# A layer-normed feed-forward kernel: first half of x as f32 through SyncE's queue, and sums of the first layer moved

## The diff under test

The first half of x is loaded by SyncE as f32 into a buffer of its own, squared from there by ScalarE and made bf16 by VectorE for the matmuls; the small table of columns goes through ScalarE's queue. GpSimd begins the weights only when the second of the four pieces is there. The dummy matmuls at the start are 10 instead of 24. The input sums stand after the gates of chunks 3, 4 and 5, and the weight sums of row 4 ahead of chunk 7. The sums over the first layer's output are made for rows 12 to 13 and 14 to 15, instead of 12 to 14 and 15; and a product of sixteen matmuls waits for a sum just ahead of the first matmul that reads it.

```diff
-        def mm_group(bk, pairs, onto=False):
+        def mm_group(bk, pairs, onto=False, late_ops={}):
             for i, (lhs, rhs) in enumerate(pairs):
+                need(t, *late_ops.get(i, ()))
                 ii = t.matmul(p[bk], lhs, rhs, start=(not onto and i == 0), stop=(i == n - 1),
...
-        col_tok = d_col.inc(sy.dma_start(cols, colp), 16)
+        col_tok = d_col.inc(sc.dma_start(cols, colp), 16)
...
-        def input_sums(xnb, bl):
+        def input_sum(xnb, bl, i, xs, toks):
...
+            fn, x, y_ = ((v.tensor_add, b11, b22), (v.tensor_sub, b21, b11), (v.tensor_sub, b12, b22),
+                         (v.tensor_add, b21, b22), (v.tensor_add, b11, b12))[i]
+            toks.append(V(lambda: fn(out, x, y_)))
...
-                ops_ready["M2"] = [hv["11", i1]]
-                ops_ready["M5"] = [hv["22", i1]]
-                ops_ready["M1"] = [V(lambda: v.tensor_add(rows(bl["M1"]), rows(h["11"]), rows(h["22"])))]
...
+                for op, q in (("M2", "11"), ("M5", "22")):
+                    ops_ready[op] = {0: [hv[q, i1 - 1]], i1: [hv[q, i1]]}
...
+                    if i0 == 0:
+                        ops_ready[op] = {}
+                    ops_ready[op][i0] = [V(fn)]
...
                 for i in range(first):
                     c = ch[i] if i < len(ch) else chunk(i, 1)
                     gate(*c)
                     give_slot(key(i), c[5])
+                    for w in beside.get(i, ()):
+                        input_sum(xnb, bl, w, xs, xs_toks)
+                w12_weight_sums(s_, PLAIN[s_])
                 for i in range(first, 2 * PLAIN[s_]):
...
-                for i0, i1 in ((0, 3), (4, 7), (8, 11), (12, 14)):
+                for i0, i1 in ((0, 3), (4, 7), (8, 11), (12, 13)):
...
-                row_plain(7)
-                xs, xs_tok = input_sums(xnb, bl)
-                w12_weight_sums(s_, PLAIN[s_])
+                xs, xs_toks = {}, []
+                row_plain(7, {3: [0, 1], 4: [2, 3], 5: [4]})
...
-            sums(15, 15)
+            sums(14, 15)
...
-                need(t, slots[key(wq)][1], *ops_ready.get(op, ()))
+                need(t, slots[key(wq)][1])
                 return mm_group(bk, [(wtile(key(wq), k), kt(bl[op], k)) for k in range(16)],
-                                onto)
+                                onto, ops_ready.get(op, {}))
...
-        ln_load(0, 0, b_x)
+        xw = f32b(0)
+        for jj in range(4):
+            ln[0, "x", jj] = d_xf[jj].inc(
+                sy.dma_start(xw[:, 2 * jj:2 * jj + 2, :],
+                             xT[jj * 256:(jj + 1) * 256, 0:N].rearrange("(j p) c -> p j c", p=128)), 16)
+        need(g, ln[0, "x", 1])
         pump(3)
         ln_load(0, 1, b_x)
         pump()
...
-        for _ in range(24):
+        for _ in range(10):
             t.matmul(p[7], ones_d, eb[:, 0, :], start=True, stop=True)
         for jj in range(4):
-            ln_square(0, b_x, b_q, jj)
+            js = slice(2 * jj, 2 * jj + 2)
+            ln[0, "sq", jj] = S(lambda: sc.activation(wide(b_q)[:, js, 0:N], xw[:, js, :], AF.Square),
+                                ln[0, "x", jj])
+            ln[0, "cast", jj] = V(lambda: v.tensor_copy(wide(b_x)[:, js, 0:N], xw[:, js, :]),
+                                  ln[0, "x", jj])
             ln_stats(0, b_x, b_q, jj)
         ln_mean(0, *lnf[0:3])
-        ln_center(0, b_x, ft[0], 0)
+        ln_center(0, b_x, ft[0], 0, xw)
```

More of the change, by code:

```diff
@@ L234, in ln_stats @@
             bm, bv = ln[th, "banks"]
-            need(t, ln[th, "sq", jj])
+            need(t, ln[th, "sq", jj], ln.get((th, "cast", jj)))
             for j in (2 * jj, 2 * jj + 1):
@@ L260, in ln_rstd, with ln_center @@
             ln[th, "rstd"] = S(lambda: sc.activation(f2, f2, AF.Exp, scale=-0.5))
-        def ln_center(th, b, ft, jj):
+        def ln_center(th, b, ft, jj, src=None):
             f0 = ln[th, "f"][0]
             js, cs = slice(2 * jj, 2 * jj + 2), slice(th * N, (th + 1) * N)
-            V(lambda: v.tensor_sub(ft(jj), wide(b)[:, js, cs],
+            V(lambda: v.tensor_sub(ft(jj), wide(b)[:, js, cs] if src is None else src[:, js, :],
                                    f0.unsqueeze(1).broadcast_to([128, 2, N])))
@@ L287, in input_sums @@
             b21, b22 = xn[:, 4:8, 0:N], xn[:, 4:8, N:2 * N]
[L288 to L296, removed]
+            out = blk[:, bl["out11"] if i < 4 else bl["out22"],
+                      i % 4 * 2048:(i % 4 + 1) * 2048].rearrange("p (k c) -> p k c", k=4)
+            xs["M2"], xs["M5"] = b11, b22
+            xs[("M1", "M4", "M3", "M7", "M6")[i]] = out
+            fn, x, y_ = ((v.tensor_add, b11, b22), (v.tensor_sub, b21, b11), (v.tensor_sub, b12, b22),
+                         (v.tensor_add, b21, b22), (v.tensor_add, b11, b12))[i]
+            toks.append(V(lambda: fn(out, x, y_)))
         def w12_weight_sums(s_, r):
@@ L319, in sums @@
                 rows = lambda b: blk[:, b, i0 * N:(i1 + 1) * N]
-                ops_ready["M2"] = [hv["11", i1]]
-                ops_ready["M5"] = [hv["22", i1]]
-                ops_ready["M1"] = [V(lambda: v.tensor_add(rows(bl["M1"]), rows(h["11"]), rows(h["22"])))]
[L323 to L326, removed]
+                for op, q in (("M2", "11"), ("M5", "22")):
+                    ops_ready[op] = {0: [hv[q, i1 - 1]], i1: [hv[q, i1]]}
+                for op, fn in (
+                        ("M1", lambda: v.tensor_add(rows(bl["M1"]), rows(h["11"]), rows(h["22"]))),
+                        ("M4", lambda: v.tensor_sub(rows(bl["M4"]), rows(h["21"]), rows(h["11"]))),
+                        ("M3", lambda: v.tensor_sub(rows(bl["M3"]), rows(h["12"]), rows(h["22"]))),
+                        ("M7", lambda: v.tensor_add(rows(h["21"]), rows(h["21"]), rows(h["22"]))),
+                        ("M6", lambda: v.tensor_add(rows(h["12"]), rows(h["12"]), rows(h["11"])))):
+                    if i0 == 0:
+                        ops_ready[op] = {}
+                    ops_ready[op][i0] = [V(fn)]
             def silu(half, row, src, tok):
@@ L378, in head_chunks, with row_plain @@
                         for i in range(n)] if jj == 3 else None
-            def row_plain(first):
+            def row_plain(first, beside):
                 ch = head(chunk, head_chunks, gate)
@@ L456, in w12_stage @@
             if head:
-                row_plain(7)
-                xs, xs_tok = input_sums(xnb, bl)
-                w12_weight_sums(s_, PLAIN[s_])
-            else:
-                xs, xs_tok = xs
-            need(t, xs_tok)
+                xs, xs_toks = {}, []
+                row_plain(7, {3: [0, 1], 4: [2, 3], 5: [4]})
+            else:
+                xs, xs_toks = xs
+            need(t, *xs_toks)
             for r in range(PLAIN[s_], 16):
                 row(r)
-            sums(15, 15)
+            sums(14, 15)
         gate_free = {}
@@ L593, in sums_here @@
                 if r == 15:
-                    ops_ready["M3"] = [a, reload_tok["M3"]]
-                    ops_ready["M6"] = [c, reload_tok["M6"]]
+                    ops_ready["M3"] = {0: [reload_tok["M3"]], 14: [a]}
+                    ops_ready["M6"] = {0: [reload_tok["M6"]], 14: [c]}
             def emit(q, r, src, tok):
@@ L636, in edge_last @@
                 if u == 2:
-                    V(lambda: v.tensor_add(most(nb["M1"]), most(o11), most(o22)),
-                      m, o_tok["22", 14], o_tok["11", 14])
+                    end["s1"] = V(lambda: v.tensor_add(most(nb["M1"]), most(o11), most(o22)),
+                                  m, o_tok["22", 14], o_tok["11", 14])
                 elif u == 3:
-                    V(lambda: v.tensor_sub(most(nb["M4"]), most(o21), most(o11)),
-                      m, o_tok["21", 14])
+                    end["s4"] = V(lambda: v.tensor_sub(most(nb["M4"]), most(o21), most(o11)),
+                                  m, o_tok["21", 14])
                 elif u == 6:
[L643 to L649, removed]
+                    ops_ready["M2"] = {0: [o_tok["11", 14]], 15: [o_tok["11", 15]]}
+                    ops_ready["M5"] = {0: [o_tok["22", 14]], 15: [o_tok["22", 15]]}
+                    a = V(lambda: v.tensor_add(kt(nb["M1"], 15), kt(o11, 15), kt(o22, 15)),
+                          o_tok["11", 15], o_tok["22", 15])
+                    ops_ready["M1"] = {0: [end["s1"]], 15: [a]}
+                    a = V(lambda: v.tensor_sub(kt(nb["M4"], 15), kt(o21, 15), kt(o11, 15)),
+                          o_tok["21", 15])
+                    ops_ready["M4"] = {0: [end["s4"]], 15: [a]}
+                    ops_ready["M7"] = {0: [V(lambda: v.tensor_add(whole(o21), whole(o21), whole(o22)))]}
             for r in range(16):
@@ L678, in build_nc @@
             ln_square(1, b_x, b_q, jj)
-        ln_center(0, b_x, ft[0], 1)
+        ln_center(0, b_x, ft[0], 1, xw)
         ln_divide(0, b_xn, ft[0], 0)
@@ L686, in head0 @@
             head_chunks(3, 0, 0, bk)
-            ln_center(0, b_x, ft[0], 2)
```

(7 more changed lines are left out.)

## The program it belongs to

```python
xn = _layernorm(x)
feats   = exp(xis) / 32 * exp(xn @ (xis[:, None] * proj).T - 0.5 * |xn|^2 * xis**2)
weights = the same of input_weights
s = einsum('bsr,or->bso', feats, weights)
h = silu(xn @ w1.T * w1_s) * (xn @ w2.T * w2_s)        # 1024 -> 4096
h = gelu(h @ h1.T * h1_s)                              # 4096 -> 4096
h = gelu(h @ h2.T * h2_s)                              # 4096 -> 4096
return x + s * silu(h @ w3.T * w3_s)                   # 4096 -> 1024
```

## Baseline

| what | value |
|---|---|
| median of 3 runs | 2379.36 us (2378.3 to 2520.87) |
| profiled execution's own time | 2378.95 us |
| its span, slowest core | 2377.9 us |
| TensorE busy | 2332.0 us, 98% of the span |
| VectorE busy | 1170.8 us, 49% |
| ScalarE busy | 435.2 us, 18% |
| mean granted TensorE clock, all cores | 0.993 to 0.995 |
| granted clock at 0 to 15, 15 to 20, 20 to 25 us | 1.00, 0.71, 0.50 |
| granted clock at 80 to 90, 90 to 100, 100 to 120 us | 1.00, 0.61, 0.94 |

### Its profile

One profiled execution on the slowest core, in us unless ns is written; L12 is line 12 of the kernel. 1 busy time (PEld: TensorE's weight loads), 2 busy tenths in 40 slices (PEclk: granted clock), 3 DMA queues, 4 the chain that ended last, 5 costly groups with the idle time before them and its releaser, 6 DMA issues.

```text
span 2377.9 us, 30054 instructions; the slowest of 8 cores (2374.2 to 2377.9 us)
## 1 busy us (share of the span) xinstructions
PE 2332.0 (98%) x10744; PEld 1052.1 (44%) x10744; DVE 1170.8 (49%) x1394; ACT 435.2 (18%) x617; POOL 229.3 (10%) x393
## 2 busy tenths in 40 slices
PE   7899999999999999999999999999999999999998
PEld 3344444444444444444444444444444444444443
DVE  4577534343543434363564777443434644343465
ACT  3122111111111111111523222111111111111111
POOL 1000000000000100012040000000000000010000
PEclk9999999999999999999999999999999999999999
DMA  7555465656675655688732455456565756565598
GB/s 108 98 80 82 75 106 89 111 85 110 125 123 91 104 96 97 103 180 130 124 107 89 72 88 89 76 92 108 89 109 84 158 94 108 92 104 97 96 193 207
DMA packets 92306, 253.69 MB, mean 107 GB/s; under 512 B 9856, under 2 KB 28416, under 8 KB 91904
## 3 DMA queue, kind: packets, MB, share of 16 engines
q0 software_dynamic: 57168, 192.96, 52.2%
q1 hardware_dynamic: 34992, 58.81, 8.1%
HBM read 415.31 MB, written 29.36 MB: 187 GB/s over the span
## 4 chain that ended last, share of the span: by engine, by line
PE 92%; DVE 4%; DMA 2%; issue 1%; ACT 0%; DVEq 0%; POOL 0%; ACTq 0%; POOLq 0%
PE pb L158 91%; DMA wring<-w3p 1%; PE pb L373 1%; DVE blk L338 1%; DMA blk<-xT 0%; DVE blk L322 0%; DVE blk L326 0%; DVE blk L323 0%; DVE blk L325 0%; DVE blk L324 0%; PE pb L237 0%; PE pb L238 0%; DVE wring L478 0%; DVE blk L271 0%; DVE blk L265 0%
## 5 line engine op out<-in xcount | busy, mean ns | idle before, releaser
L158 PE MATMUL pb<-blk,wring 128*128 128x512 bf16 x9904 | 2145.3, 380 | 27.2 <-DVE blk L338 12.5
L158 PEld LDWEIGHTS pb<-blk,wring 128*128 128x128 bf16 x9904 | 969.1, 98 | 1203.1 <-issue 41.5
L478 DVE TENSOR_TENSOR wring<-wring 128x2048 bf16<-128x2048 bf16 x216 | 264.8, 1226 | 231.4 <-PE pb L158 178.4
L545 DVE TENSOR_TENSOR tmp<-pb,tmp 128x512 f32<-128x512 f32 x72 | 49.8, 692 | 365.5 <-PE pb L158 364.6
L485 DVE TENSOR_TENSOR wring<-wring 128x2048 bf16<-128x2048 bf16 x144 | 176.4, 1225 | 15.7 <-DVE wring L478 0.9
L601 ACT ACTIVATE blk<-tmp,cols 128x512 bf16<-128x512 f32 x128 | 92.4, 722 | 400.7 <-DVE tmp L545 227.9
L601 ACT ACTIVATE blk<-pb,cols 128x512 bf16<-128x512 f32 x64 | 44.0, 688 | 606.6 <-PE pb L158 606.6
L158 PE MATMUL pb<-blk 128*128 128x512 bf16 x640 | 138.6, 379 | 0.0
L187 POOL DMA_DIRECT2D wring<-h1p x128 | 68.0, 531 | 722.5 <-PE pb L158 721.8
L187 POOL DMA_DIRECT2D wring<-h2p x128 | 68.0, 531 | 705.6 <-PE pb L158 683.9
L523 DVE TENSOR_TENSOR tmp<-pb,tmp 128x512 f32<-128x512 f32 x72 | 49.8, 692 | 171.0 <-PE pb L158 170.1
(11 more groups left out here) (86 smaller groups left out, 646.6 us busy)
## 6 DMA issues: line engine op xcount, KB each, us to landing
wring<-h1p POOLq DMA_DIRECT2D x128, 512.0 KB, 7.5
wring<-h2p POOLq DMA_DIRECT2D x128, 512.0 KB, 7.6
wring<-w12p POOLq DMA_DIRECT2D x64, 512.0 KB, 8.8
wring<-w3p POOLq DMA_DIRECT2D x32, 512.0 KB, 10.3
blk<-xT SPq DMA_DIRECT2D x32, 256.0 KB, 6.9
y<-blk SPq DMA_DIRECT2D x32, 256.0 KB, 3.4
blk<-xT POOLq DMA_DIRECT2D x16, 256.0 KB, 21.2
s_hbm<-blk SPq DMA_DIRECT2D x16, 256.0 KB, 2.0
```

What stands on the lines that cost most here:

```text
L158: ii = t.matmul(p[bk], lhs, rhs, start=(not onto and i == 0), stop=(i == n - 1), skip_group_check=onto)
L478: tok = V(lambda: v.tensor_add(wring[:, so, :], wring[:, slots[ka][0], :], wring[:, slots[kb][0], :]), *toks, slots[ka][1], slots[kb][1])
L545: a = V(lambda: v.tensor_add(tb, p[bb], ta), m, vv, t_free.get(2 * par + 1))
```

## Measured

The edit saved 1.1% of the run time.

With the change the kernel takes 2351.78 us (2351.59 to 2351.99), against 2379.0 us before (with one run more than ahead of the prediction): a ratio of 0.9887 with a 95% interval from 0.9867 to 0.9906, 27.2 us less, inside the range forecast. One of the four runs before (2520.87 us) fell in a slow state of the chip, and the ratio leaves it out. The profiled execution took 2351.66 us; its slowest core has a span of 2350.6 us, and the granted clock is 0.996 to 0.998 on all cores, 0.993 to 0.995 before.

What follows compares the result with a forecast made beforehand. The prediction took TensorE, busy for 98% of the span, to bound the kernel, leaving its waits and the low clock after them to win. Its terms, 12.5 + 11 + 2.5 = 26 us, gave 2353 us, range 2345 to 2363.

Steps and rivals of the forecast that it cites:

- The input sums: Ahead of row 4, first layer: moving input and weight sums wins the 10.5 us wait and low clock behind it, 12.5 us.
- Between the layers: First layer to h1, two token blocks: late wait and regrouped sums win 5 to 6 us each, 11 us for two.
- the remaining wait: Between first layer and h1: about 1 us of wait was expected to stay, with the clock holding.
- The head: Kernel start: the last piece of x's first half, squared at 13.01 us, comes sooner, winning 2.5 us.
- starts sooner and alone: Kernel start: x's transfer is hardly shorter, but starts sooner and alone, with weights behind it; counted at 2.5 us.
- The sum: Whole kernel: 12.5 + 11 + 2.5 = 26 us won, so 2353 us.
- The way to a slower kernel: Kernel start: f32 pieces crowd until about 29 us, 16 us late; held-back weights and second half cost 15 more: 2384 us.

## Looking back

### Why the prediction was right, and where its terms were not

The main cause of the 27.2 us is that two kinds of VectorE work no longer stand between TensorE's matmuls. One is the row of input and weight sums ahead of row 4 of the first layer: moved by itself it took 12.6 us (8.1 to 17.4) off the time, and on the median core 11.7 us off the stretch before row 5. The other is the last row's product between the first layer and h1: on the median core the stretch with that passage became 7.8 us shorter in the first token block and 7.0 us in the second, 14.8 us together; with x loaded the old way it was 6.8 and 7.4 us, 14.2 us together. The new way of x, in the change's name, gave nothing measurable: alone it took 2381.6 us beside 2381.1, and in the rest of the change, with 24 dummy matmuls at the start either way, 2353.1 us with it and 2354.0 without.

**The input sums: right, and of the right size.** The prediction took all of the wait of 10.5 us and 2 us of low clock behind it, 12.5 us. The sums fit between the gates of the chunks, because VectorE had 2.7 us of idle time in each and two sums take 2.56 us. These are a gate before the change and two sums after it, on the slowest cores:

```profile
84.73 0.75 DVE L338 SCALAR_TENSOR_TENSOR blk<-pb,cols,stg 128x512 bf16<-128x512 f32 x1 [2.70 <-PE pb L158]
```

```profile
75.21 2.56 DVE L296 TENSOR_TENSOR blk<-blk 128x2048 bf16<-128x2048 bf16 x2
```

With the input and weight sums alone moved, TensorE's clock stayed at 1.00 from 80 to 120 us where it had been 1.00, 0.61 and 0.94.

**Between the layers: the right mechanism, too small.** The prediction counted 11 us for two passages, with about 1 us of wait left at each. The runs showed 14.8 us and no wait left. The step that failed is the remaining wait, and with it the size of the second passage, which the prediction took to be like the first: the wait there was 5.65 us and not 5.12. The two waits and the 1.8 us of low clock that it saw behind one make 14.4 us, near the 14.2 us that the change won with x loaded the old way. With the new way of x the first stretch is another 1.0 us shorter, where a wait of 0.6 us near 167 us is gone too, and the second 0.4 us longer. The second wait, on the slowest core before the change:

```profile
1498.96 11.31 PE L158 MATMUL pb<-blk,wring 128*128 128x512 bf16 x45 [5.65 <-DVE blk L338]
```

No wait is left because the sums over rows 12 and 13 are now made in row 14 and not among row 15's work, so VectorE makes the product sooner. In the slowest core's timeline after the change, that product (line 342) ends at 246.47 us, and the copy that follows the last matmul of M2, the first product of h1, begins only at 247.72:

```profile
226.01 0.69 DVE L323 TENSOR_TENSOR blk<-blk 128x1024 bf16<-128x1024 bf16 x1
...
245.72 0.75 DVE L342 SCALAR_TENSOR_TENSOR blk<-pb,cols,stg 128x512 bf16<-128x512 f32 x1 [0.17 <-DVE tmp L456]
...
247.72 0.59 ACT L515 COPY tmp<-pb 128x512 f32<-128x512 f32 x1 [1.34 <-PE pb L160]
```

Of the 5.12 us of wait, the kernel in which only the last matmuls wait for late sums left 1.72 us, and the one in which only the sums were regrouped left 2.45 us; their savings of 3.4 and 2.7 us are together more than the gap, so it closed. The clock adds to it. After a wait of 1.72 us the granted clock stayed at 1.00 on all eight cores; after 2.24 us it fell on four of eight, after 2.45 us on five, after 2.98 us on seven, and after the 5.12 us before the change it read 0.89 from 255 to 270 us on all eight. A fall to half speed (1.2 GHz) cost 1.3 to 1.7 us here, by the passages of cores with and without it, and 2.9 us on the one core where the clock stayed low for longer (0.77 from 1488 to 1503 us, where six others read 0.89 and one 1.00). That is why the medians of the two parts run singly win only 13.0 us and the whole 14.8 us: where the clock held, the single runs won 18.0 us together, more than the whole, as two ways of closing one gap should. On whether the same wait costs the clock or not, the Trainium skill's page "TensorE: Matmul & The Clock Gate", in the section "Part 1: The HAM clock gate (the "warmup" mystery)", says that the gate's watch is free-running and does not start with the kernel, so that the point of change varies. The traces agree in that the same wait did not always end the same way: with the sums regrouped alone, two cores waited the same 2.45 us and ran on at 1.00 and 0.89.

**The head, that is x as f32 through SyncE's queue: wrong, 2.5 us forecast and none measured.** The step that failed is that x "starts sooner and alone", so that its last piece lands 2.5 us earlier. Over the eight cores that piece was squared at 12.5 to 13.8 us before the change and at 11.2 to 13.1 after it: 1.3 us earlier on the first core, 0.7 on the last. These are the squares and the rates of two neighbouring cores in the profiled run of the whole change; the first piece and the last, core 2 and then core 3:

```profile
8.64 1.06 ACT L687 ACTIVATE blk<-blk 128x1024 bf16<-128x1024 f32 x1 [5.20 <-DMA blk<-xT]
...
12.59 1.06 ACT L687 ACTIVATE blk<-blk 128x1024 bf16<-128x1024 f32 x1 [0.19 <-DMA blk<-xT]
```

```profile
7.19 1.06 ACT L687 ACTIVATE blk<-blk 128x1024 bf16<-128x1024 f32 x1 [3.75 <-DMA blk<-xT]
...
11.21 1.06 ACT L687 ACTIVATE blk<-blk 128x1024 bf16<-128x1024 f32 x1 [0.22 <-DMA blk<-xT]
```

```profile
core 2: us, PE busy (x) PEld busy (x) DVE busy (x) ACT busy (x) POOL busy (x), PEclk, DMA share, GB/s
2.70:7.00 4.30, 4.08 (x10) 1.31 (x10) 0.68 (x4) 0.73 (x2) 0.00 (x0) 1.00 0.88 140
...
core 3: us, PE busy (x) PEld busy (x) DVE busy (x) ACT busy (x) POOL busy (x), PEclk, DMA share, GB/s
2.70:7.00 4.30, 4.27 (x10) 1.31 (x10) 0.68 (x4) 0.73 (x2) 0.00 (x0) 1.00 0.98 247
```

From 2.7 to 7 us core 3 moves 247 GB/s and core 2 140, and core 2 has its last piece 1.4 us later. In this run all the odd cores come first (237 to 256 GB/s against 129 to 140). On the early cores the layer norm's sums ended sooner and row 5's copy came at 103.3 to 104.3 us; on the late ones at 105.5 to 105.7. The kernel's time is that of its slowest core, so what the early cores win is not seen: the median core's span was 2.7 us shorter with the new way of x than without it, both with 24 dummies, and the time 0.9 us. The Trainium skill's page "HBM Reference", section "Specifications (TRN2)", says that the two cores of a domain share its bandwidth. The traces fit that in part: in each of the three profiled runs with f32 pieces one core of each pair of neighbours (0 and 1, 2 and 3, and so on) had the higher rate, and not the same one in each run. They do not show it to be the cause, because times are counted from each core's own start and no run shows how the starts of two neighbours lie to each other. Another candidate is how the cores are started: in all twelve of these pairs the core with the higher rate is the one whose first DMA records lie 54 us to 20 ms ahead of its first instruction, and 12 us on its neighbour. The cause stays open.

Two more things were set against those 0.7 us on the late cores. With 10 dummies TensorE idles for 3.7 us on the slowest core before x is there, and it does the sums that follow at a granted clock of 0.50, so that ScalarE begins to square the mean at 17.6 us there, where the last core before the change did so at 16.9. With 24 dummies the sums ran at the full clock, and the time was not measurably other. And the held-back weights bring the second half of x later: its first square is at 28.1 us on core 2, at 23.9 on core 3, and at 25.2 to 27.0 on all cores before the change.

**The sum.** The forecast of 26 us came out near 27.2 in part by luck: the two errors, nearly 4 us too little between the layers and 2.5 us too much at the head, go against each other.

**The way to a slower kernel** was that the f32 pieces crowd each other out until 29 us. This did not come: the last piece was squared from 13.1 us or earlier on every core. The second half of x did come later on the late cores, but by 1 to 3 us only.

### What to carry to other kernels

When a wait of the bottleneck engine is for one late tile, two cuts are to be had, and here it took both to close the gap: let the reader begin without that tile, and take other work out of the way of the engine that makes it. Count the low clock behind a wait together with the wait, and value a partial cut by what wait it leaves, since here 2 us left over could still cost the clock. A faster first load on all cores at once is worth only what the last core gets of it.

### What was not expected of the hardware

A wait of 2.45 us on TensorE cost the clock on some cores and not on others in one and the same run, and the fall cost 1.7 us on top of the wait. And the same loads, issued at the same point of each core's own time, were not served evenly: 247 GB/s on one core and 140 on its neighbour in the first microseconds, so that x was there 1.4 us apart. Before the change two neighbours were uneven too, by up to 1.3 us.
